# One bias piece stored from the scalar engine's queue, and the bias windows loaded by four transfers of 96 rows

## The chip, the cores and the metric

The kernel runs on eight cores of one Trainium2 chip. Each core has its own four sequences and all the weights; the cores exchange nothing. The metric is the device time of the slowest core in microseconds (us). Engines are named as in the profile: PE is TensorE (PEld its weight loads), DVE is VectorE, ACT is ScalarE, POOL is GpSimd, SP is SyncE, which here only issues DMAs. The three runs before gave 90.53, 90.57 and 89.62 us, median 90.53.

## The reference, cut to what matters

```python
# x: (32, 256, 128), 16 heads of 8; T = 256
rel  = sign(i - j) * log1p(|i - j|)
bias = relu(rel[..., None] * w1 + b1) @ w2 + b2              # (16, T, T), depends on i - j alone
attn = softmax(q @ k.T / sqrt(8) + bias)
x    = layernorm(x + (attn @ v) @ w_out + b_out)
r    = sigmoid(xr @ W_r.T);  k = relu(xk @ W_k.T) ** 2       # xr, xk mix a token with the one before it
out  = layernorm(x + r * (k @ W_v.T))
```

The bias of a head is a table of 511 values, one for each distance i - j. Every 128 x 256 tile of the bias is a sliding window over that table.

## The kernel before, in words

**Work.** A core does 4 sequences of 16 heads. Heads go in pairs: 8 pairs in a sequence. For a pair, `bias(b, p)` puts the bias of both heads into PSUM, `scores(b, j)` adds the products of queries and keys for two pairs (four heads, one `j`), `exp(b, p)` on ACT takes the exponential of a pair (128 x 1024), and `values(b, j)` multiplies the exponentials of four heads with v. After its last heads, a sequence goes through projection, normalisation, the channel mixing and the second normalisation; these parts are laid between the pairs of the next sequence.

**Order.** Every engine runs a list of calls written out by hand, in program order. On PE the part around the change is: the table of the bias, the q and k projections of sequences 0 to 2, `pick_rows`, `project_v(0)`, two `keep_clock` matmuls of zeros, `bias(0, 0)`, `bias(0, 1)`, `scores(0, 0)`, `pick_rows(0, 2)`, `bias(0, 2)`, `bias(0, 3)`, `scores(0, 1)`, `pick_rows(0, 3)`, `values(0, 0)`, `bias(0, 4)`, and so on to `bias(0, 7)`. A wait at the head of PE's list holds everything behind it.

**The bias on its way to the matmul.** The table (as 128 partitions x 128 values, four quadrants of the distances by 32 rows) is split by DVE into three bf16 pieces whose sum is the FP32 value. Each piece (32 KB) is stored to DRAM by one DMA as 32 rows of 512; the DRAM side of that store is a pattern of 4 quadrants x 32 rows x 128 values, the SBUF side is 128 partitions x 128 values. From DRAM, `load_windows` loads into `win`, 96 partitions: piece `i` takes partitions 32i to 32i + 31, and partition s of a piece holds the whole run of values beginning at value s, so that 32 shifted copies lie in 32 partitions. `bias` then multiplies with `three` (three stacked identities), which adds the pieces.

**DMAs.** All DMAs are issued by SP, in this order around the change: three stores of pieces (line 347), 13 window loads (line 352), the load of `x_all`, `store_parts(2)` and `load_rows(2)` (q and k of sequence 2 through DRAM), later the same for sequence 3 and the results. The 13 window loads are: for heads 0 to 3, two loads of 32 rows x 4032 bytes and two of 32 rows x half of that; then three loads of 32 rows x 4032 bytes for each further four heads. `bias(0, p)` waits for the loads of its heads (`win_loaded`, line 1029), and only for b = 0: the windows stay for the other sequences.

**ACT** around the change: `make_pick`, then `high_parts(0)`, `high_parts(1)`, `copy_rows(0, 0)`, ..., `exp(0, 0)`.

Of the kernel before, what the change touches and what calls it, by code (L numbers as in the profile page):

```python
# [13 lines left out]
P = 128  # L14
# [6 lines left out]
NREL = 2 * T  # L21
# [3 lines left out]
QH = 4  # L25
NQ = H // QH
# [8 lines left out]
SHIFTS, PIECES = 32, 3  # L35
BROWS = SHIFTS * PIECES
QUADS = P // SHIFTS
# [5 lines left out]
FFN, WO, MU, BV, BO, WCOLS = 0, 3 * C, 4 * C, 4 * C + 2, 4 * C + 3, 5 * C + 3  # L43

WARM = (512, 256, )
WIN_LOADS = ((2, 4), (4, 6), (6, 8))
MIXED = (0, 1, )

def program(nc, x_tok, xT_in, first_weights, pick_in, weights, rel_weights, bh_in, out_tok):

    pieces_dram = nc.dram_tensor("pieces_dram", (PIECES, SHIFTS, NREL), BF16, kind="Internal")
# [4 lines left out]
    with ctx:  # L56
        def sb(name, shape, dt=FP32):
            return ctx.enter_context(nc.sbuf_tensor(name, shape, dt))
# [4 lines left out]
        def sem(name):  # L63
            return ctx.enter_context(nc.semaphore(name))
# [32 lines left out]
        pieces = sb("pieces", [P, PIECES, NREL // QUADS], BF16)  # L97
        win = sb("win", [BROWS, H * NREL], BF16)
# [91 lines left out]
        pieces_ready = sem("bias_pieces_ready")  # L190
# [8 lines left out]
        hidden_ready = sem("hidden_ready")  # L199
        table_ps = sem("table_in_psum")  # L200
        pieces_stored = [sem(f"bias_piece{i}_stored") for i in range(PIECES)]
        win_loaded = [sem(f"windows_loaded{i}") for i in range(2 + len(WIN_LOADS))]
        warm_done = sem("warm_done")
        w_ps = sem("weights_in_psum")
        w_step = sem("weights_step")
# [69 lines left out]
        DMA = 16  # L275
        FILLS = 2 + B + 2 * B + 1 + 2 + 1
        def done(g, h=0):

            return g + 1 + (h if g == B - 1 else g >= B)

        def tiles_of(g, h):

            return range(h, h + 1) if g == B - 1 else range(NT)
# [35 lines left out]
        @block.sync  # L319
        def _(sp):  # L320
            sp.dma_start(rel_w[:], rel_weights).then_inc(ld_rel, DMA)
            sp.dma_start(w_first[:, 0:2 * C], first_weights[:, 0:2 * C]).then_inc(ld_qk, DMA)
            sp.dma_start(xT[:, 0, :], xT_in[:, 0, :]).then_inc(xT_first_loaded, DMA)
            sp.dma_start(w_first[:, 2 * C:], first_weights[:, 2 * C:]).then_inc(ld_v, DMA)
            sp.dma_start(xT[:, 1:, :], xT_in[:, 1:, :]).then_inc(xT_rest_loaded, DMA)
            sp.dma_start(w_all[:], weights).then_inc(ld, DMA)

            def store_parts(b):

                sp.wait_ge(lo_ready, b * 2 + 2)  # L330
                sp.dma_start(bass.AP(parts_dram[0][b - SPREAD], 0, [[PRODUCTS * T, P], [PART * T, PRODUCTS // PART], [1, PART * T]]),
                             parts[0][b][:].rearrange("p u t -> p (u t)").bitcast(FP32)[:, None, :].to_broadcast([P, PRODUCTS // PART, PART * T])
                             ).then_inc(parts_stored[0][b - SPREAD], DMA)
                for part in range(PART):
                    sp.dma_start(bass.AP(parts_dram[1][b - SPREAD], part * PRODUCTS // PART * T, [[PRODUCTS * T, P], [T, PRODUCTS // PART], [1, T]]),
                                 parts[1][b][:, part, None, :].bitcast(FP32).to_broadcast([P, PRODUCTS // PART, T])).then_inc(parts_stored[1][b - SPREAD], DMA)

            def load_rows(b):

                for c in range(2):  # L340
                    sp.wait_ge(parts_stored[c][b - SPREAD], DMA * (1 + c))
                    sp.dma_start(qk_rows[b][:, c], bass.AP(parts_dram[c][b - SPREAD], 0, [[T, P], [P * T, NQ], [1, T]])).then_inc(rows_loaded[b - SPREAD], DMA)

            def store_piece(i):

                sp.wait_ge(pieces_ready, i + 1)
                sp.dma_start(bass.AP(pieces_dram, i * SHIFTS * NREL, [[P, QUADS], [NREL, SHIFTS], [1, NREL // QUADS]]), pieces[:, i, :]).then_inc(pieces_stored[i], DMA)

            def load_windows(i, first, last, loaded):

                sp.wait_ge(pieces_stored[i], DMA)
                sp.dma_start(win[i * SHIFTS:(i + 1) * SHIFTS, 2 * first * NREL:2 * last * NREL - SHIFTS],
                             bass.AP(pieces_dram, (i * SHIFTS + 2 * first) * NREL, [[1, SHIFTS], [1, 2 * (last - first) * NREL - SHIFTS]])).then_inc(win_loaded[loaded], DMA)

            def store(g, h=0):

                if g < B - 1:
                    sp.wait_ge(x2_by_act, g + 1)
                else:
                    sp.wait_ge(x2_by_dve, done(g, h) - B + 1)  # L360
                first, last = tiles_of(g, h)[0], tiles_of(g, h)[-1] + 1
                sp.dma_start(out_tok[:, g % B * NT + first:g % B * NT + last, :], x2[g % 2][:, first:last, :]).then_inc(out_stored[g % 2], DMA)


            store_piece(0)
            store_piece(1)
            store_piece(2)
            load_windows(0, 0, 2, 0)
            load_windows(1, 0, 2, 0)
            load_windows(2, 0, 1, 0)  # L370
            load_windows(2, 1, 2, 1)
            for n, (first, last) in enumerate(WIN_LOADS):
                for i in range(PIECES):
                    load_windows(i, first, last, 2 + n)
            sp.dma_start(x_all[:], x_tok).then_inc(x_loaded, DMA)
            store_parts(2)
            load_rows(2)
            store_parts(3)
            load_rows(3)
            store(0)  # L380
            store(1)
            store(2)
            store(3, 0)
            store(3, 1)

            sp.wait_ge(verdict_ready, 1)
            doubt = sp.value_load(verdict[0:1, 0:1])
            for i in range(2):
                sp.wait_ge(out_stored[i], DMA * stores(i, B))
            with sp.If(doubt < P):  # L390
                sp.dma_start(bh[:], bh_in).then_inc(g_loaded, DMA)
                sp.wait_ge(g_table_ready, 1)
                sp.dma_start(g_table_dram.ap(), g_table).then_inc(g_table_stored, DMA)
                sp.wait_ge(g_table_stored, DMA)
                for a in range(NT):

                    sp.dma_start(g_bias[:, :, a, :],
                                 bass.AP(g_table_dram, T - a * P - P + 1, [[1, P], [NREL, H], [1, T]])).then_inc(g_loaded, DMA)
                for b in range(B):
                    store(B + b)  # L400
                for i in range(2):
                    sp.wait_ge(out_stored[i], DMA * stores(i, 2 * B))
# [93 lines left out]
        def _(act):  # L496
# [10 lines left out]
            def make_pick():  # L507

                act.wait_ge(blocks_made, P // SHIFTS)
                act.wait_ge(pick_cleared, 1)  # L510
                for c in range(2):
                    for part in range(PART):
                        by_product = pick[:, c, part, :].rearrange("p (i a b) -> p i a b", a=PART, b=PART)
                        of_part = by_product[:, :, part, :] if c else by_product[:, :, :, part]
                        nc.scalar.activation(of_part, block32[:, :, None].to_broadcast([P, SHIFTS, PART]), ACT.Copy).then_inc(pick_ready, 1)

            def high_parts(b):

                act.wait_ge(qk_ps, b + 1)
                act.wait_ge(biases_scaled, 1)  # L520
                for c in range(2):
                    nc.scalar.activation(flipped(c, parts[c][b][:, 0, :]), tiles(qk_bank[b][:, c * T:(c + 1) * T]), ACT.Identity, bias=bqk[:, c:c + 1]).then_inc(hi_ready, 1)  # L522
# [57 lines left out]
                nc.scalar.activation(th[g % 2][:, queries(g, h)], behind(g, h)[3][:, queries(g, h)], ACT.Tanh, scale=0.5).then_inc(th_ready, 1)  # L580

            make_pick()
            high_parts(0)
            high_parts(1)
            copy_rows(0, 0)
# [369 lines left out]
        def _(pe):  # L955
# [68 lines left out]
            def bias(b, p):  # L1024

                e, n = p % 2, b * PAIRS + p
                if b == 0:
                    pe.wait_ge(win_loaded[0] if p == 0 else win_loaded[1 + p // 2], DMA if p == 1 else DMA * PIECES)
                if n == 0:
                    pe.wait_ge(three_made, 1)  # L1030
                elif n == 1:

                    pe.wait_ge(table_shifted, 1)
                    pe.wait_ge(lo_ready, 2 * 2)
                else:

                    pe.wait_ge(exp_ready, n - 1)
                for h in range(2):
                    for q in range(P // SHIFTS):
                        nc.tensor.matmul(score[e][q * SHIFTS:(q + 1) * SHIFTS, h * NT * T:(h + 1) * NT * T], three[:, :], window(2 * p + h, q),  # L1040
                                         start=True, stop=False, tile_position=(0, q * SHIFTS))
# [324 lines left out]
```

## Time and profile before

| | us |
|---|---|
| median of 3 runs (range) | 90.53 (89.62 to 90.57) |
| the profiled execution's own time | 90.53 |
| its span (first to last instruction, slowest core, core 5) | 88.7 |
| spans of the eight cores | 86.0 to 88.7 |
| busy on core 5: PE / ACT / DVE / POOL | 77.2 / 55.0 / 31.7 / 18.6 |
| share of PE in the chain of work that ended last | 68% |

The span is the time between the first and the last instruction on a core, and the time of a run is longer than it by what lies around the program, here 90.53 - 88.7 = 1.8 us. The chain of work is followed back from the last instruction, at each step to what released it. The clock column is the granted clock of PE as a share of full speed. The share of DMA is the mean over the core's 16 DMA engines, so that 1.00 means all sixteen are moving packets (a packet that overlaps two stretches can push one of them above 1).

### The profile page before, as it was taken

The numbers are of one execution on the slowest core, as the hardware profiler recorded it, in microseconds if no ns is written. First come the engines' busy times: TensorE is split into PE (matmuls) and PEld (weight loads), VectorE is DVE, ScalarE is ACT, GpSimd is POOL, SyncE is SP. The second block draws the span as 40 slices with busy tenths as digits, with TensorE's granted clock in tenths as the row PEclk, the third lists the DMA queues.
The fourth block names the chain that finished last, engine by engine and source line by source line (L and its number), as shares of the span: only waits on it lengthen the run. The fifth ranks groups of instructions, "written<-read, shape, count | busy, mean of one in ns | idle before, by whom it ended". The sixth has DMA issues, their size and how long they took to land.

```text
span 88.7 us, 2125 instructions; the slowest of 8 cores (86.0 to 88.7 us)
## 1 busy us (share of the span) xinstructions
PE 77.2 (87%) x836; PEld 45.1 (51%) x836; DVE 31.7 (36%) x133; ACT 55.0 (62%) x93; POOL 18.6 (21%) x59
## 2 busy tenths in 40 slices
PE   6999998699999999999999999999999739988100
PEld 3278774264466665455434557435447328876000
DVE  4153569000003103008307005917004954488710
ACT  6861683782866679578488768388987312376300
POOL 5726940000000290000320000431000330223400
PEclk9999999975999999999999999999999995699996
DMA  0895469999278000001959500000020000001030
GB/s 2 166 127 202 91 219 206 171 272 384 93 192 272 17 0 0 7 0 56 355 85 268 198 0 7 0 4 0 0 67 0 0 0 0 0 0 59 31 100 6
DMA packets 6405, 8.11 MB, mean 91 GB/s; under 512 B 984, under 2 KB 5144, under 8 KB 6392
## 3 DMA queue, kind: packets, MB, share of 16 engines
q1 hardware_dynamic: 6392, 7.94, 33.1%
q8 instruction: 7, 0.11, 0.5%
q14 instruction: 6, 0.05, 0.2%
HBM read 5.22 MB, written 2.72 MB: 90 GB/s over the span
## 4 chain that ended last, share of the span: by engine, by line
PE 68%; DVE 13%; ACT 10%; issue 3%; POOL 2%; DVEq 0%; ACTq 0%
PE score L1040 16%; PE bank L1068 12%; PE score L1053 8%; ACT p_all L534 6%; PE bank L989 4%; PE score L962 4%; PE bank L1003 3%; DVE st L757 3%; PE bank L1014 2%; PE bank L1102 2%; PE bank L1081 2%; DVE x L772 2%; PE bank L1091 2%; DVE mv L763 2%; POOL rstd L470 2%
## 5 line engine op out<-in xcount | busy, mean ns | idle before, releaser
L534 ACT ACTIVATE p_all<-score 128x1024 f32<-128x1024 f32 x32 | 31.0, 1021 | 14.3 <-PE score L1053 14.3
L1040 PE MATMUL score<-win,three 96*32 96x512 bf16 x256 | 18.5, 397 | 1.4 <-ACT p_all L534 1.3
L1068 PE MATMUL bank<-p_all,v_aug 128*32 128x256 f32 x256 | 17.6, 395 | 0.0
L470 POOL TENSOR_TENSOR rstd<-var,neghalf 128x2 f32<-128x2 f32 (+1 forms) x10 | 6.5, 649 | 39.0 <-DVE var L766 39.0
L1040 PEld LDWEIGHTS score<-win,three 96*32 96x32 bf16 x256 | 6.1, 99 | 9.9 <-issue 4.2
L1068 PEld LDWEIGHTS bank<-p_all,v_aug 128*32 128x32 f32 x256 | 6.8, 110 | 5.4 <-issue 1.2
L1053 PEld LDWEIGHTS score<-qk_rows 32*128 32x128 f32 x128 | 5.0, 190 | 7.2 <-issue 5.5
L1053 PE MATMUL score<-qk_rows 32*128 32x256 f32 x128 | 8.3, 336 | 0.0
L455 POOL TENSOR_TENSOR xb<-x_all,bo_row 128x256 f32<-128x256 f32 x4 | 2.8, 730 | 18.1 <-DVE bo_row L740 18.1
L725 DVE COPY v_aug<-bank 128x128 f32<-128x128 f32 x8 | 1.8, 284 | 12.2 <-PE bank L1014 12.2
L786 DVE TENSOR_TENSOR x<-bank,xb 128x256 f32<-128x256 f32 x3 | 1.3, 425 | 11.8 <-PE bank L1102 11.8
L527 ACT ACTIVATE qk_rows<-bank 128x512 fp32r<-128x512 f32 x8 | 4.7, 604 | 0.7 <-PE bank L1003 0.7
L435 POOL MEMSET v_aug<- 128x1024 f32 x4 | 3.6, 956 | 2.4 <-DVE pieces L704 2.4
L962 PE MATMUL score<-const-float32-0.0 128*128 128x256 f32 x10 | 4.1, 518 | 0.0
L989 PE MATMUL bank<-xT,w_first 128*128 128x256 f32 x12 | 4.1, 473 | 0.0
L714 DVE SCALAR_TENSOR_TENSOR q_parts<-bank,w_first,q_parts 128x256 fp32r<-128x256 f32 x3 | 1.4, 481 | 6.9 <-ACT k_parts L522 6.9
L958 PE MATMUL score<-const-float32-0.0 128*128 128x512 f32 (+1 forms) x4 | 2.9, 877 | 0.8 <-PEq L1360 0.8
L802 DVE SCALAR_TENSOR_TENSOR xT<-xT,w_all,x1T 128x256 f32<-128x256 f32 x4 | 1.8, 481 | 4.9 <-POOL xT L464 4.9
L522 ACT ACTIVATE q_parts<-bank,w_first 128x256 fp32r<-128x256 f32 x3 | 1.4, 477 | 3.0 <-PE bank L989 3.0
L989 PEld LDWEIGHTS bank<-xT,w_first 128*128 128x128 f32 x12 | 2.8, 239 | 0.9 <-issue 0.4
L542 ACT ACTIVATE num<-bank 128x512 f32<-128x512 f32 (+1 forms) x5 | 2.5, 519 | 1.2 <-PE bank L1068 1.2
L1003 PE MATMUL bank<-q_parts,pick 32*128 32x256 f32 x16 | 3.1, 302 | 0.0
(139 smaller groups left out, 111.1 us busy)
## 6 DMA issues: line engine op xcount, KB each, us to landing
win<-pieces_dram SPq DMA_DIRECT2D x11, 126.0 KB, 3.2
q_parts_dram<-q_parts SPq DMA_DIRECT2D x2, 512.0 KB, 5.7
k_parts_dram<-k_parts SPq DMA_DIRECT2D x4, 256.0 KB, 5.4
qk_rows<-q_parts_dram SPq DMA_DIRECT2D x2, 512.0 KB, 4.9
qk_rows<-k_parts_dram SPq DMA_DIRECT2D x2, 512.0 KB, 5.1
x_all<-x_tok SPq DMA_DIRECT2D x1, 512.0 KB, 5.7
xT<-xT_in SPq DMA_DIRECT2D x1, 384.0 KB, 5.8
out<-x SPq DMA_DIRECT2D x3, 128.0 KB, 1.7
```

The costliest lines, as they stand in the source:

```text
L435: pool.memset(v_aug[b][:], 0.0).then_inc(fills_made, 1)
L455: pool.tensor_tensor(xb[:, b * NT:(b + 1) * NT, :], x_all[:, b * NT:(b + 1) * NT, :], bo_row[:, None, :].to_broadcast([P, NT, C]), ALU.add ...
L470: pool.tensor_tensor(rstd[i][g % 2][:, us], var[i][g % 2][:, us], neghalf[:, us], ALU.pow).then_inc(rstd_ready[i], 1)
L527: nc.scalar.activation(qk_rows[b][:, :, j, :].bitcast(FP32R), pick_bank[j % 2][:].rearrange("p (c t) -> p c t", c=2), ACT.Copy).then_inc(r ...
L534: nc.scalar.activation(p_pair(b, p).rearrange("p h a t -> p (h a t)"), score[p % 2][:], ACT.Exp).then_inc(exp_ready, 1)
L958: nc.tensor.matmul(bank[0][:, 0:columns], zeros[:, 0:P], zeros[:, 0:columns], start=True, stop=True)
L962: nc.tensor.matmul(free[:, 0:T], zeros[:, 0:P], zeros[:, 0:T], start=True, stop=True)
L989: m = nc.tensor.matmul(qk_bank[b][:, c * T:(c + 1) * T], wqkv[:, c * C:(c + 1) * C], xT[:, b, :], start=True, stop=True)
L1003: m = nc.tensor.matmul(pick_bank[j % 2][:, c * T:(c + 1) * T], pick[r:r + QH * DH, c, part, :], parts[c][b][r:r + QH * DH, part, :], start ...
L1040: nc.tensor.matmul(score[e][q * SHIFTS:(q + 1) * SHIFTS, h * NT * T:(h + 1) * NT * T], three[:, :], window(2 * p + h, q), start=True, stop ...
L1053: m = nc.tensor.matmul(score[e][:, (h * NT + a) * T:(h * NT + a + 1) * T], qk_rows[b][r:r + ROWS, 1, j, a * P:(a + 1) * P].bitcast(FP32R), ...
L1068: m = nc.tensor.matmul(value_bank[g * VC:(g + 1) * VC, c * T:(c + 1) * T], v_aug[b][:, a, j * QH + g, :], p_all[b % 2][:, j * QH + g, a, : ...
```

## The change

The first window set needs three pieces; the change touches how pieces are stored and how windows are loaded.

- The store of the second piece (`store_piece(1)`) goes from SP's list to ACT's, between `make_pick` and `high_parts(0)`. It is the same DMA, issued by ACT. The stores of the pieces 0 and 2 stay on SP.
- The 13 window loads become 4, one for each four heads. Each waits for all three pieces, and loads 96 rows of 4032 bytes. Its DRAM side is a pattern of 3 pieces x 32 shifts x 2016 values, its SBUF side 96 partitions x 2016 values. The bytes loaded are nearly the same.
- `bias(0, p)` waits for the one load of its four heads.

```diff
-            def load_windows(i, first, last, loaded):
-
-                sp.wait_ge(pieces_stored[i], DMA)
-                sp.dma_start(win[i * SHIFTS:(i + 1) * SHIFTS, 2 * first * NREL:2 * last * NREL - SHIFTS],
-                             bass.AP(pieces_dram, (i * SHIFTS + 2 * first) * NREL, [[1, SHIFTS], [1, 2 * (last - first) * NREL - SHIFTS]])).then_inc(win_loaded[loaded], DMA)
+            def load_windows(j):
+
+                for i in range(PIECES):
+                    sp.wait_ge(pieces_stored[i], DMA)
+                sp.dma_start(win[:, QH * j * NREL:QH * (j + 1) * NREL - SHIFTS],
+                             bass.AP(pieces_dram, QH * j * NREL, [[SHIFTS * NREL, PIECES], [1, SHIFTS], [1, QH * NREL - SHIFTS]])).then_inc(win_loaded[j], DMA)
...
             store_piece(0)
-            store_piece(1)
             store_piece(2)
-            load_windows(0, 0, 2, 0)
-            load_windows(1, 0, 2, 0)
-            load_windows(2, 0, 1, 0)
-            load_windows(2, 1, 2, 1)
-            for n, (first, last) in enumerate(WIN_LOADS):
-                for i in range(PIECES):
-                    load_windows(i, first, last, 2 + n)
+            load_windows(0)
+            load_windows(1)
+            load_windows(2)
+            load_windows(3)
             sp.dma_start(x_all[:], x_tok).then_inc(x_loaded, DMA)
...
+            def store_piece(i):
+
+                act.wait_ge(pieces_ready, i + 1)
+                act.dma_start(bass.AP(pieces_dram, i * SHIFTS * NREL, [[P, QUADS], [NREL, SHIFTS], [1, NREL // QUADS]]), pieces[:, i, :]).then_inc(pieces_stored[i], DMA)
+
...
             make_pick()
+            store_piece(1)
             high_parts(0)
...
                 if b == 0:
-                    pe.wait_ge(win_loaded[0] if p == 0 else win_loaded[1 + p // 2], DMA if p == 1 else DMA * PIECES)
+                    pe.wait_ge(win_loaded[p // 2], DMA)
```

## Rows read from the trace of the kernel before

**Rows 1.** Spans and clocks by core: core, us from first to last instruction, mean granted clock.

```profile
core 0: 86.7 us, clock 0.986
core 1: 87.1 us, clock 0.987
...
core 5: 88.7 us, clock 0.952
...
core 7: 86.0 us, clock 0.963
```

**Rows 2.** Chain of waits, core 5: start us, us, what.

```profile
11.42 1.09 PE bank L1014 x8
12.51 0.87 PE score L962 x4
13.38 0.98 PE score L1040 x16
...
14.85 1.93 ACT p_all L534 x2
```

**Rows 3.** Timeline, DVE and ACT, core 5: start us, us, engine line op.

```profile
7.07 0.29 DVE L704 TENSOR_TENSOR pieces<-table,pieces 128x128 bf16<-128x128 f32 x1
...
8.60 0.48 ACT L522 ACTIVATE q_parts<-bank,w_first 128x256 fp32r<-128x256 f32 x1 [2.81 <-PE bank L989]
```

**Rows 4.** Timeline of SP, core 5 (the first line asks 7.6:8.4 alone).

```profile
7.09 1.10 SPq L347 DMA_DIRECT2D pieces_dram<-pieces  x2
...
9.10 5.87 SPq L352 DMA_DIRECT2D win<-pieces_dram  x13
15.02 0.42 SPq L375 DMA_DIRECT2D x_all<-x_tok  x1
...
24.78 0.36 SPq L342 DMA_DIRECT2D qk_rows<-k_parts_dram  x1
```

**Rows 5.** One window load of line 352, core 5: duration ns, start, then its landing.

```profile
L352 SPq DMA_DIRECT2D win<-pieces_dram x1: 336/336/336, 10.0 to 10.0; - x1
...
DMA to landing us min/median/max: 2.7/2.7/2.7
```

**Rows 6.** DMA issues of the page: KB each, us to landing.

```profile
win<-pieces_dram SPq DMA_DIRECT2D x11, 126.0 KB, 3.2
...
x_all<-x_tok SPq DMA_DIRECT2D x1, 512.0 KB, 5.7
```

**Rows 7.** Stretches, core 0: from:to, length, clock, DMA share, GB/s.

```profile
7.75:8.25 0.50, 1.00 0.26 59
8.25:8.75 0.50, 1.00 0.29 65
8.75:9.25 0.50, 1.00 0.26 58
...
10.50:10.75 0.25, 1.00 0.74 306
...
19.00:20.00 1.00, 1.00 1.00 391
```

**Rows 8.** Timeline of PE, core 5: the bias matmuls of sequence 0.

```profile
13.31 1.05 PE L1040 MATMUL score<-win,three 96*32 96x512 bf16 x16
...
19.77 1.95 PE L1040 MATMUL score<-win,three 96*32 96x512 bf16 x16
...
23.64 0.62 PE L1040 MATMUL score<-win,three 96*32 96x512 bf16 x8
24.49 0.62 PE L1040 MATMUL score<-win,three 96*32 96x512 bf16 x8 [0.23 <-ACT p_all L534]
```

**Rows 9.** The same on core 0, the pairs 0 and 1, and the pair 6.

```profile
13.69 1.05 PE L1040 MATMUL score<-win,three 96*32 96x512 bf16 x16
...
22.80 0.62 PE L1040 MATMUL score<-win,three 96*32 96x512 bf16 x8
```

**Rows 10.** The same on core 7, the pairs 0 and 1.

```profile
12.71 1.05 PE L1040 MATMUL score<-win,three 96*32 96x512 bf16 x16 [0.79 <-DMA win<-pieces_dram]
```

**Rows 11.** Timelines of POOL and PE, core 5: first users of x_all and of sequence 2's rows.

```profile
30.43 2.79 POOL L455 TENSOR_TENSOR xb<-x_all,bo_row 128x256 f32<-128x256 f32 x4 [18.15 <-DVE bo_row L740]
...
42.77 0.51 PE L1053 MATMUL score<-qk_rows 32*128 32x256 f32 x8
```

**Rows 12.** Stretches, core 5: PE, PEld, DVE, ACT, POOL busy, clock, DMA share, GB/s.

```profile
15.30:18.70 3.40, 2.40 (x36) 1.32 (x40) 0.03 (x1) 2.66 (x4) 0.00 (x0) 1.00 0.90 153
18.70:22.10 3.40, 3.40 (x40) 1.46 (x33) 0.00 (x0) 1.73 (x3) 0.00 (x0) 0.50 1.02 380
```

More of the change, by code:

```diff
@@ L45 @@
 WARM = (512, 256, )
-WIN_LOADS = ((2, 4), (4, 6), (6, 8))
 MIXED = (0, 1, )
@@ L201, in program @@
         pieces_stored = [sem(f"bias_piece{i}_stored") for i in range(PIECES)]
-        win_loaded = [sem(f"windows_loaded{i}") for i in range(2 + len(WIN_LOADS))]
+        win_loaded = [sem(f"windows_loaded{i}") for i in range(NQ)]
         warm_done = sem("warm_done")
```

## The prediction

> **What bounds the kernel now.** I read the cores first: spans of 86.0 to 88.7 us, the slowest core 5 at a clock of 0.952 where cores 0 and 1 have 0.986 [rows 1]. The profiled execution took 90.53 us, which is also the median of the runs; 1.8 us of it lie around core 5's span, and my sum is made against core 5. Then the chain of waits around the change: PE runs from `project_v` through the zero matmuls of `keep_clock` straight into the first bias matmuls, and from there the chain passes between PE and ACT's exponentials [rows 2]. The windows do not stand in it: before the first bias matmul on core 5 no DMA is named [rows 8]. How near they are is told by core 7, which comes to that point at 12.71 us, sooner than the others, and has waited 0.79 us for a window load there [rows 10]. So what this change must not do is deliver the windows later than PE wants them: 13.31 us on core 5, 13.69 on core 0 [rows 8, 9]. Whatever PE waits there goes to the end nearly in full, as all that follows is released by PE or by exponentials of PE's scores.
>
> **The stores.** In the list of SP, the second and third stores begin at 7.09 and take 1.10 us together, so the third begins at about 7.66 [rows 4]. The last piece is ready at 7.07 + 0.29 = 7.36 [rows 3]. Without the second store ahead of it, the third can begin at about 7.4, 0.25 us sooner. On ACT, the second store's issue takes some 0.55 us, half of that 1.10, from about 7.1 on; ACT's next work is at 8.60 after 2.81 us of idling [rows 3], so it is hidden with 0.9 us to spare. If an issue on ACT took over 1.5 us, `high_parts(0)` would be late by the rest; nothing shows that. The piece that lands last decides: the window load of the third piece was issued at 10.02 when it waited for it [rows 5], so all pieces have landed at 10.0 - 0.25, about 9.8 us.
>
> **The loads removed.** Thirteen issues fill SP from 9.10 to 14.97 [rows 4]; four take some 1.7 us and end near 11.5. The load of `x_all` is then issued at 11.5 in place of 15.02, and the parts of sequence 2 when DVE has them ready. Nobody waits for either: the first users are at 30.43 and 42.77 [rows 11]. The freed issue time is worth nothing.
>
> **The loads added.** Here is the decision. A load of 32 rows x 4032 bytes, 126 KB [rows 6], uses all sixteen DMA engines: with such loads the share rises to 0.74 in a quarter microsecond and 1.00 later, while the three piece stores before them keep the share at 0.26, 0.29 and 0.26, which is 4 engines of 16, for 1.5 us on end [rows 7]. Their SBUF side has 128 partitions, their DRAM side counts 4 quadrants in its outermost place; the loads count 32 in both. The row thus says that a transfer is cut along the outermost count, the smaller of the two sides, and not along its partitions. The new load counts 3 pieces in the DRAM side's outermost place and 96 partitions in SBUF. Cut the same way it runs on 3 engines.
>
> The Trainium skill, page "DMA: Bandwidth & Descriptors", section "Why a DMA increments its semaphore by 16 and not by 1", says that the number of engines is the largest one up to 16 that divides the slowest dimension of both sides: 4 for the stores, with which the trace's 0.26 to 0.29 agrees, and 3 for the new loads. It also says that a transfer of the sync or scalar queue takes the lowest-numbered engines, so that all four loads would share the same three; no row shows that.
>
> One engine's rate: 306 GB/s at a share of 0.74 is 306 / (0.74 x 16) = 25.8 GB/s, and 391 / 16 = 24.4 GB/s when all cores load at full share [rows 7]. With three engines a core the memory is lightly loaded, so I take 25.8. A new load is 96 x 4032 = 387 KB, 129 KB an engine, 5.0 us. Its fixed part: a 126 KB load landed 2.7 us after its issue [rows 5], of which 8.1 KB an engine are 0.3 us, so 2.4 us. The fixed part counts once, the four loads being issued well before their turn. If all four use the same engines they land at
> 9.8 + 2.4 + 5.0 = 17.2, then 22.2, 27.2 and 32.2 us.
> PE wants the first at 13.31 and waits 3.9 us. It waits again at pairs 2, 4 and 6, for its work between these is about 3 us against 5.0 us a load. Pair 6 stood at 23.64 [rows 8] and cannot start before 32.2: **8.6 us later**. That is the whole sum of the four waits, not to be added to them. From it goes 0.4 us: pairs 6 and 7 start 0.85 us apart before, with a wait for an exponential in between [rows 8], which will long be done, so they start about 0.44 apart. Core 0 gives nearly the same end: with its pair 6 at 22.80 [rows 9] it is 9 us late on 86.7.
>
> Covers: `x_all` and the parts of sequence 2 sit behind the windows on those three engines. `x_all` (512 KB) and the stores of the parts (1 MB) bring 96 KB an engine, 3.7 us, so the parts have landed by about 37 us; their rows are two loads of the size of `x_all`, which takes 5.7 us [rows 6], so they are in by about 45 to 48. Sequence 2's first scores move from 42.77 [rows 11] to about 51, 3 us after that; `xb`, from 30.43 to about 39, has `x_all` by 35. Without these margins the rest would come on top.
>
> **The clock.** On core 5, PE was busy for 2.40 of 3.40 us before 18.70 and then ran at 0.50 clock, the 1.2 GHz level, until 22.10 [rows 12]. Core 5 was 0.38 us ahead of core 0 at the first bias matmul and 0.84 us behind it at pair 6 [rows 8, 9]: such a stretch costs 1.2 us. Between the window loads PE will now be busy only 3 of 5 us, so the clock will fall on most cores; what falls before 32 us is hidden in the waits, what reaches beyond costs up to 1.2 us for each such stretch. I put 0.5 us.
>
> Sum: 90.53 + 8.6 - 0.4 + 0.5 = 99.2 us.
>
> **Rivals.**
> First, three engines, but others for each load, so that the loads run beside each other. All are then in by about 19 us, the first at 17.2; the delay is 17.2 - 13.31 = 3.9 us and the time 94.4. For it: nothing in the rows says which engines a transfer takes. Against it: share 0.26 to 0.29 with three stores in flight, issued 0.5 us apart, never shows two of them beside each other on different engines [rows 7].
>
> Second, on the other side, not slower: a load is cut along its destination, or along partitions, and takes all sixteen. Then it moves 24 KB an engine in 0.9 us and lands at 9.8 + 2.4 + 0.9 = 13.1, before 13.31: time 90.4. It decides at one point, PE's first wait, and is hidden while the landing stays below 13.3. The stores' destination is the DRAM side, with 4 quadrants, so cutting by destination would fit their share too; that is what speaks for it. The new load's destination has 96 partitions. The Trainium skill, same page, section "Rules for kernel authors", advises to coalesce many small transfers into one large, as those under 64 KB pay mostly overhead; it would make this the rule that counts, with 90.4 us.
>
> Third, sixteen engines, but slowed by all cores loading at once: window loads among the 13 landed after 3.2 us as a median [rows 6], and a load three times as big would come 1 to 1.5 us late: 91.6 us.
>
> **How the numbers follow.** Same three engines: 0.84. Three changing engines: 0.05, 94.4. Sixteen, hidden: 0.07, 90.4. Sixteen, late: 0.04, 91.6. The bounds within the likeliest: at 24.4 GB/s an engine the loads take 1.2 us longer in all, two more stretches at half clock bring 2.4 us: 102.8. Without core 5's slow stretches the slowest core would be core 1 with 87.1, some 1.6 us less, and a fixed part shorter by 1 us brings 96.6. So 99.2, range 96.4 to 103.0, which holds nearly all of the first case and leaves out the others. A difference of 1% is about what this kernel's measurement can tell from none. Slower by over 1%: the first two cases, and most of the last, 0.92; within 1%: 0.06; faster: 0.02, for the store 0.25 us sooner and an SP free sooner, with core 7's wait [rows 10] as the only place that could use it.
>
> **What would show it.** DMA share near 3/16 = 0.19 and some 75 to 80 GB/s from about 12 us on, in place of 0.7 to 1; the four loads landing 5 us apart, the last near 32; PE waiting for `win` four times, about 3.9, 2.3, 2 and 2 us; ACT's idle time growing by the same; clock levels of 0.5 between 14 and 35 us. Wrong would be: a share near 1 with landings near 13 us (second rival), landings all within 2 us of each other near 18 (first rival), or a sequence 2 whose scores wait for their rows.

## The result and the profile after

The changed kernel takes 103.32 us as the median of 12 runs (101.59 to 108.52), against 90.52 us before (89.62 to 92.8, also 12). The ratio is 1.133 with a 95% interval of 1.125 to 1.141, which is 102.6 us on 90.5; the median over all runs lies above that because some executions of both kernels are disturbed by a lower clock of one die, and the ratio leaves these out. The profiled execution took 101.65 us, its slowest core (core 2) 99.9 us, so 1.8 us lie around the span as before. The forecast was 99.2 us with a range of 96.4 to 103.0. The kernel became slower by 12 us where 8.7 were forecast: the direction and the mechanism are the forecast ones, and the size lies near the upper end of the range.

The timeline of SP in the changed kernel, core 2 (start us, us, queue, line, operation, out<-in, count), against [rows 4]:

```profile
6.41 1.51 SPq L346 DMA_DIRECT2D pieces_dram<-pieces  x2
9.79 4.17 SPq L352 DMA_DIRECT2D win<-pieces_dram  x4
14.02 6.07 SPq L371 DMA_DIRECT2D x_all<-x_tok  x1
20.14 0.58 SPq L330 DMA_DIRECT2D q_parts_dram<-q_parts  x1
20.77 7.54 SPq L334 DMA_DIRECT2D k_parts_dram<-k_parts  x2
```

The first window load is issued at 9.79, where 9.8 was forecast. The first three issues take 0.78, 0.71 and 0.69 us and the fourth 1.68, against 0.34 us for a load of 32 rows [rows 5], and the single issue of `x_all` behind them holds SP for 6.07 us. The stretches of DMA on the same core (from:to, length, clock, share of the 16 engines, GB/s):

```profile
13.00:14.00 1.00, 1.00 0.20 73
14.00:15.00 1.00, 1.00 0.19 60
15.00:16.00 1.00, 0.90 0.20 60
16.00:17.00 1.00, 0.50 0.19 52
17.00:19.00 2.00, 0.50 0.18 69
```

Three engines of sixteen are 0.19. That is the share for as long as nothing but windows moves, where it was 0.74 to 1.00 before [rows 7]. The timeline of PE, the bias matmuls of sequence 0, core 0, against [rows 9]:

```profile
18.92 1.90 PE L1042 MATMUL score<-win,three 96*32 96x512 bf16 x16 [5.48 <-DMA win<-pieces_dram]
25.39 1.90 PE L1042 MATMUL score<-win,three 96*32 96x512 bf16 x16 [2.99 <-DMA win<-pieces_dram]
30.51 1.93 PE L1042 MATMUL score<-win,three 96*32 96x512 bf16 x16
35.32 1.05 PE L1042 MATMUL score<-win,three 96*32 96x512 bf16 x16 [0.93 <-DMA win<-pieces_dram]
39.37 1.05 PE L1042 MATMUL score<-win,three 96*32 96x512 bf16 x16
```

These are the pairs 0, 2, 4, 6 of sequence 0 and the first of sequence 1. Pair 6 starts at 35.32 where it started at 22.80: 12.5 us later, and core 0's span went from 86.7 to 98.8, 12.1 us. All of the loss is made before pair 6; the rest of the kernel gives 0.4 us back. The chain of waits of core 2 (start us, us, what) names one thing for the whole stretch:

```profile
7.38 2.32 DMA pieces_dram<-pieces
...
12.29 22.76 DMA win<-pieces_dram
35.05 0.04 issue
35.09 1.05 PE score L1042 x16
```

The fourth load is issued at 12.29 and lands at 35.05. The landing records of that core have the four loads at 19.1, 25.1, 30.1 and 35.05. Each window load has three parts there, one for each engine (those of the first landed at 18.0, 18.7 and 19.1). The load of `x_all` has sixteen: thirteen had landed by 24.9 us, and the last three came at 35.0, 35.6 and 36.3, with the fourth window load and behind it. It landed 22.3 us after its issue, where it took 5.7 before [rows 6].

### The profile page after: what moved, and what is told of

The parts are those of the page before. It is cut to its first block, busy times and chain, and to the rows that moved or that the text cites. A ratio compares the mean times of both kernels' runs of the same rounds, so it can differ in the third digit from the quotient of the medians.

```text
span 99.9 us, 2120 instructions; the slowest of 8 cores (97.6 to 99.9 us)
## 1 busy us (share of the span) xinstructions
PE 80.7 (81%) x836; PEld 46.6 (47%) x836; DVE 31.7 (32%) x133; ACT 54.9 (55%) x93; POOL 18.7 (19%) x59
## 4 chain that ended last, share of the span: by engine, by line
PE 46%; DMA 25%; DVE 13%; ACT 5%; issue 3%; SPq 2%; POOL 1%; DVEq 0%; ACTq 0%
DMA win<-pieces_dram 23%; PE score L1042 11%; PE bank L1070 9%; PE score L1055 5%; DVE st L759 2%; DMA pieces_dram<-pieces 2%; SPq L352 2%; PE bank L1104 2%; PE bank L1005 2%; PE bank L1083 2%; DVE x L774 2%; PE bank L1093 2%; DVE mv L765 1%; POOL rstd L466 1%; PE bank L1138 1%
## 5 line engine op out<-in xcount | busy, mean ns | idle before, releaser
L1042 PE MATMUL score<-win,three 96*32 96x512 bf16 x256 | 19.8, 428 | 8.8 <-DMA win<-pieces_dram 8.7
L1055 PE MATMUL score<-qk_rows 32*128 32x256 f32 x128 | 9.0, 359 | 0.0
L1005 PE MATMUL bank<-q_parts,pick 32*128 32x256 f32 x16 | 3.6, 340 | 0.0
L1005 PE MATMUL bank<-k_parts,pick 32*128 32x256 f32 x16 | 3.2, 309 | 0.0
## 6 DMA issues: line engine op xcount, KB each, us to landing
x_all<-x_tok SPq DMA_DIRECT2D x1, 512.0 KB, 22.3
```

What stands on the lines that cost most here:

```text
L1005: m = nc.tensor.matmul(pick_bank[j % 2][:, c * T:(c + 1) * T], pick[r:r + QH * DH, c, part, :], parts[c][b][r:r + QH * DH, part, :], start ...
L1055: m = nc.tensor.matmul(score[e][:, (h * NT + a) * T:(h * NT + a + 1) * T], qk_rows[b][r:r + ROWS, 1, j, a * P:(a + 1) * P].bitcast(FP32R), ...
```

## The experiments

The theory: a DMA is cut over as many engines as the outermost counts of both sides allow, here 3, and the four loads queue on the same three. The rivals: the ACT-issued store has a part; a large transfer is late by its size and its one wait, whatever the engines; the fallen clock costs what the forecast lacks. Each experiment's median is set beside the runs of the kernel before in the same series. There were three series, in which the kernel before took 90.54 us (90.04 to 93.77), 92.85 (89.78 to 93.36) and 92.92 (90.52 to 93.79), so a microsecond between medians says little by itself, and the traces carry more.

**The store alone.** The kernel before with `store_piece(1)` moved to ACT, the 13 loads kept.

> Only the second piece's store goes to ACT; the 13 window loads stay. Theory (three DMA engines pace the loads): the store is worth nothing, time within 0.5% of the kernel before, ACT idle before 8.60 unchanged, third piece's loads issued about 0.25 us sooner. Rival (the store from ACT's queue lands late or holds ACT): the loads of the second piece are issued later than 9.6 us, the first bias matmul later than 13.7, time 1 to 3 us longer.

Measured: 90.55 us (90.34 to 93.49) against 90.54 (90.04 to 93.77). ACT's timeline on core 2:

```profile
5.10 0.68 ACT L514 ACTIVATE pick<-block 128x64 fp32r<-128x64 f32 x4
7.06 1.09 ACTq L519 DMA_DIRECT2D pieces_dram<-pieces  x1
8.60 0.47 ACT L526 ACTIVATE q_parts<-bank,w_first 128x256 fp32r<-128x256 f32 x1 [2.82 <-PE bank L994]
```

The issue took 1.09 us, twice what it was on SP, and still ended 0.45 us before ACT was needed. ACT works on at 8.60 as before [rows 3]. The third store was issued at 7.38 us on that core in place of 7.65, but it landed at 9.65 where it had landed at 9.68: the expected quarter of a microsecond did not reach the loads. The store's move is worth nothing and costs nothing that these runs can tell.

**The loads alone.** The changed kernel with all three stores on SP.

```diff
             store_piece(0)
+            store_piece(1)
             store_piece(2)
...
             make_pick()
-            store_piece(1)
```

> Only the loads change; all three stores stay on SP. Theory (three DMA engines): the same time as the changed kernel within 0.5 us (ratio to before 1.12 to 1.14), the DMA share about 0.19 between 13 and 19 us, the last window landing at about 35 us. Rival (the store on ACT has part in the loss): clearly less than the changed kernel's, ratio below 1.10.

Measured: 102.95 us (101.65 to 103.24), ratio to before 1.131 (1.122 to 1.141). The whole loss is in the loads, and the last window landed at 34.99 on core 4, the slowest, as expected. The share of DMA missed: it was 0.47 on that core, not 0.19.

```profile
13.00:19.00 6.00, 0.85 0.47 131
```

Here the issue of `x_all` took 0.46 us and did not stick, so `x_all` moved beside the first window load. That load then took 10.1 us (median of the eight cores) and the second 5.0, against 9.3 and 6.0 in the changed kernel, where `x_all` moved beside the second.

**Sixteen engines for the same transfers.** Only the order of the 96 rows is another, so that the DRAM pattern counts 32 outermost.

```diff
-  [[SHIFTS * NREL, PIECES], [1, SHIFTS], [1, QH * NREL - SHIFTS]]
+  [[1, SHIFTS], [SHIFTS * NREL, PIECES], [1, QH * NREL - SHIFTS]]
...
-            pool.tensor_copy(three[:], block32[0:BROWS, :]).then_inc(three_made, 1)
+            pool.memset(three[:], 1.0) ...      # then two affine_selects: ones where 0 <= p - 3c <= 2
```

> The four loads of 96 rows stay, with the same bytes, but the rows are ordered shift by shift: the DRAM pattern is 32 shifts x 3 pieces x 2016 values, partition 3s + i holds shift s of piece i, and the matrix of identities is built to match (two more POOL instructions while POOL waits). Theory (the outermost count sets the engines): 16 engines, share near 1 from about 11.3 us, the first windows land by 13.1 to 13.5 us, time within 1% of the kernel before. Rival (one large transfer that waits for all three pieces and lands as a whole is late by its size): the first windows land after 15 us and the time stays above before by more than 3%.

Measured: 94.07 us (93.12 to 96.58) against 90.54 (90.04 to 93.77). The 12 us are down to 3.5 with the same four transfers, waits and bytes, and the share of DMA on core 0 is what the theory asks:

```profile
12.00:13.00 1.00, 1.00 0.69 246
13.00:14.00 1.00, 1.00 1.08 351
```

But the expectation of "within 1%" missed. The first load was issued at 9.96 on core 0 and its landing is this, where a load of 32 rows on that core landed in 3.2 us:

```profile
L352 SPq DMA_DIRECT2D win<-pieces_dram x1: 637/637/637, 10.0 to 10.0; - x1
...
DMA to landing us min/median/max: 4.4/4.4/4.4
```

So PE waits for it at pair 0 on core 0:

```profile
14.40 1.05 PE L1048 MATMUL score<-win,three 96*32 96x512 bf16 x16 [1.51 <-DMA win<-pieces_dram]
```

What that leads to stands in the cores of that execution:

```profile
core 0: 91.4 us, clock 0.916
core 1: 87.1 us, clock 0.990
core 2: 90.3 us, clock 0.952
core 3: 87.2 us, clock 0.987
```

Cores 1 and 3 did not wait, keep the clock and need no more time than before. The other six waited 0.6 to 1.5 us, and on all of them the clock fell between 18.1 and 20.5 us. On cores 0 and 2 it is at half from 18.1 to 24.9 and from 20.2 to 23.6, and they need 3 to 4 us more than cores 1 and 3. The rival's landing "after 15 us" came on cores 5 and 7 alone (15.3), but its direction is right: here coalescing made the first landing later, and the fallen clock made the loss larger.

**Only the first load on three engines.** Heads 0 to 3 by one new transfer, the others by nine loads of 32 rows, with the second store on ACT.

> Only heads 0 to 3 are loaded by the new transfer with 3 pieces outermost; heads 4 to 15 keep nine loads of 32 rows; the second store is on ACT. Theory (three engines for the one load, and the others share all sixteen): the first windows land at 17.2 to 19.1 us, PE waits 3.6 to 5.5 us once, then no wait over 0.5 us for windows; time 94 to 96.5 us. If the half clock costs beyond the wait, up to 1.2 us more. Rival (the later loads queue behind each other anyway): as late as the changed kernel, 102 us.

Measured: 104.54 us (103.74 to 105.23), against 90.54 for the kernel before. Both forecasts missed on how: the later loads were not late, the first one was. It is issued at 9.73 on core 2 and PE starts like this:

```profile
23.35 1.90 PE L1045 MATMUL score<-win,three 96*32 96x512 bf16 x16 [9.78 <-DMA win<-pieces_dram]
```

With all sixteen engines busy (share 1.05 and 182 GB/s from 16 to 18 us) the one load took 13.6 us on this core and 12.3 on core 0, against 9.3 in the changed kernel: beside full traffic a transfer on three engines was slower than at the head of a queue of its like. On core 0, pair 0 starts at 22.07 and pair 6 at 34.78, that is 8.4 and then 12.0 us later than before: 3.6 us are lost between the two without a wait for windows, at half clock (from 16.0 to 33.1 us). It is what the half clock cost there, where no load covered it.

**One load at a time.** The changed kernel, each load issued after the one before has landed, `x_all` last.

```diff
+                if j:
+                    sp.wait_ge(win_loaded[j - 1], DMA)
                 sp.dma_start(win[:, QH * j * NREL:QH * (j + 1) * NREL - SHIFTS],
```

> The changed kernel, but each window load is issued when the one before has landed, and x_all only after the fourth. This measures one load alone: the prediction took 2.4 us fixed and 5.0 us at 25.8 GB/s for each of 3 engines, 7.4 us. Theory A (the first load's 9.3 us came from what was issued behind it): the first lands 7.4 us after its issue, at 17.2, the others at 24.6, 32.0 and 39.4, PE's pair 6 starts at about 39.5, and the time is about 106 us. Theory B (the early loads are slow by themselves, whatever is queued): the first still takes 9 us or more and lands at 19, time about 108 us.

Measured: 119.69 us (118.82 to 123.59), against 92.85 for the kernel before. The issues on core 2, each released by the landing before it:

```profile
9.72 0.78 SPq L354 DMA_DIRECT2D win<-pieces_dram  x1
...
18.99 0.71 SPq L354 DMA_DIRECT2D win<-pieces_dram  x1
...
28.73 0.69 SPq L354 DMA_DIRECT2D win<-pieces_dram  x1
...
38.82 0.68 SPq L354 DMA_DIRECT2D win<-pieces_dram  x1
48.08 0.34 SPq L374 DMA_DIRECT2D x_all<-x_tok  x1
```

One load by itself takes 9.3 to 10.1 us from issue to the next issue on this core, and 8.1 to 10.5 on all eight, not 7.4: theory B was right about the first, and had not seen that the others, by themselves, would be as slow (its 108 us missed as did A's 106). Where the time is, in stretches of that run, core 2:

```profile
22.00:24.00 2.00, 0.50 0.19 67
24.00:26.00 2.00, 0.50 0.20 65
```

The second load runs at 65 to 67 GB/s on its three engines, some 22 GB/s each, with nothing else in flight.

**x_all held back.** The changed kernel with `sp.wait_ge(win_loaded[3], DMA)` ahead of the load of `x_all`.

> The changed kernel, but SP waits for the fourth window load before it issues x_all and what follows. Theory A (x_all and the stores of the parts, moving beside them from 20 to 25 us, slow the second load; 6.0 us in place of 5.0): the second load lands 5 us after the first, the fourth about 1 us sooner than 35, at 34; time 0.5 to 1 us less than the changed kernel, 102, as long as sequence 2's rows, which are issued later, are in by PE's first use of them at about 55. Theory B (nothing of that matters): landings and time unchanged.

Measured: 102.18 us (101.05 to 102.81). That is inside the range of the changed kernel's own runs, so the landings have to tell. Core 1, whose bias matmuls begin within 0.04 us of the changed kernel's on core 2 (19.18, then 25.16):

```profile
19.14 1.90 PE L1043 MATMUL score<-win,three 96*32 96x512 bf16 x16 [5.12 <-DMA win<-pieces_dram]
24.29 1.90 PE L1043 MATMUL score<-win,three 96*32 96x512 bf16 x16 [1.67 <-DMA win<-pieces_dram]
29.41 1.93 PE L1043 MATMUL score<-win,three 96*32 96x512 bf16 x16
34.55 1.93 PE L1043 MATMUL score<-win,three 96*32 96x512 bf16 x16
```

The second landing comes 5.1 us after the first in place of 6.0, the fourth at 34.2: theory A, on this core. Over the eight cores the median of that gap fell from 6.0 to 5.1 us, but three cores still had 5.7 to 6.2, and from the first issue to the fourth landing it took 24.8 us in place of 25.1. The other traffic thus costs the load beside it some 0.9 us, and the whole row of four only some 0.3. And pairs 4 and 6 on core 1 have no wait for a load any more: they follow 5.1 us apart, which is PE's own work at half clock. On core 2 the queued loads move at 79 GB/s from 19 to 24 us (share 0.19), 26 GB/s an engine.

**Zeros in the waits.** Matmuls of zeros in PE's waits, to hold the clock.

```diff
             keep_clock(bank[1])
+            for n in range(10):
+                keep_clock(bank[n % 2])
             bias(0, 0)
...
+            pe.wait_ge(lo_ready, 2 * 3)
+            for n in range(4):
+                keep_clock(bank[5])
             bias(0, 2)                       # the same loop ahead of bias(0, 4) and bias(0, 6)
```

> The changed kernel with matmuls of zeros in PE's waits for the windows: ten more before pair 0, four before each of the pairs 2, 4 and 6 (into a bank that nobody reads then). Theory (the landing of the fourth load sets the time and the half clock until 33 us is hidden in the waits): the clock stays at 1.00 on most cores, the fourth load still lands at 35, pair 6 starts at 35 and the time is that of the changed kernel within 0.7 us. Rival (the half clock is what costs the 3 us over the forecast): 100 us or less.

Measured: 104.93 us (103.5 to 105.77), outside both expectations. The clock fell all the same on all cores, later and for a shorter time. Where it was at half, the zeros took 3.1 us in place of 2.0, so that on core 2 pair 6 started at 38.07, 2.9 us after its windows had landed (35.18): on six cores the zeros were in the way themselves, and these cores tell nothing. On cores 1 and 5 the clock was back for good from 24.4 and 25.7 us on, until 87 us or later:

```profile
34.88 1.05 PE L1042 MATMUL score<-win,three 96*32 96x512 bf16 x16
36.52 1.05 PE L1042 MATMUL score<-win,three 96*32 96x512 bf16 x16
```

These are their pairs 6. The fourth loads had landed at 34.83 and 36.48, so pair 6 followed the landing at once. Core 1 had a span of 98.4 us, against 99.1 in the changed kernel, with a fourth landing 0.9 us sooner. Those two cores speak for the theory: full clock before the landing bought nothing.

**Only the last load on three engines.** The kernel before with the store on ACT and heads 12 to 15 by the new transfer.

> The kernel before with the second store on ACT and only the heads 12 to 15 loaded by the transfer with 3 pieces outermost, issued after the nine other loads at about 13.5. At the prediction's sizes (2.4 + 5.0 us) it lands at 21 and is hidden before pair 6 at 22.8: time within 1% of before. At the size of one load beside full traffic (13.6 us for the load of the first heads with the others behind it) it lands at about 27 and the time is 3 to 5 us longer, 94 to 96.

Measured: 94.14 us (94.07 to 94.82), against 92.92 (90.52 to 93.79) for the kernel before. The load was issued at 13.51 on core 2 and landed at 24.5, and on the eight cores at 23.3 to 24.5, between the two sizes expected. On core 6 it was waited for:

```profile
24.58 1.05 PE L1047 MATMUL score<-win,three 96*32 96x512 bf16 x16 [1.60 <-DMA win<-pieces_dram]
```

That core was the slowest (92.4 us), and its clock was at half for 6.8 us from 26.3 on. Six cores had their clock fall before, at 17.4 to 18.7 us, on three of them for 10.2 us, and these three had spans of 91.1 to 91.8 with no wait for the load. Which of the two set the median was not separated.

**The first group by piece.** As the kernel with the shift outermost, but heads 0 to 3 by four loads of 32 rows into every third partition.

> As the kernel with the shift outermost (16 engines), but the first four heads are loaded piece by piece as before, by four loads of 32 rows; only the other three groups are loads of 96 rows. Theory (what cost 3.5 us there is the first group's landing 1.2 us later, with the clock falling after PE's wait): PE does not wait for windows, time within 1% of before, 90.5. Rival (large loads cost by themselves, by contention with the rest): 93 to 94 us again.

Measured: 92.69 us (90.61 to 93.25) against 92.85 (89.78 to 93.36) for the kernel before in this series: no difference seen, though both spread too widely to exclude 1%. That PE would not wait for windows held on three of the eight cores. Cores 0 and 1 waited for the first group, and four cores waited 1.1 to 1.6 us for the second. On core 0, the slowest of that execution, it was

```profile
13.89 1.05 PE L1055 MATMUL score<-win,three 96*32 96x512 bf16 x16 [1.40 <-DMA win<-pieces_dram]
```

and its clock fell at 17.5 us for 6.8 us (span 90.7). Core 3 waited 1.59 us at pair 2 and kept the clock. So the time agrees with the theory, but the reason given for it holds in part only. Large loads on sixteen engines are no gain, and no clear loss once the first group comes by small ones.

**Fewer zeros ahead of the first bias matmul.** The store on ACT, the two `keep_clock` calls before `bias(0, 0)` taken out.

> The kernel before with the second store on ACT and without the two matmuls of zeros that stand just ahead of the first bias matmul; the 13 loads stay. If their 1.0 us is in the way, the first bias matmul starts with its windows at about 12.7 in place of 13.3 to 13.7 and the time falls by 0.5 to 0.9 us. Rival (the idle time before it lets the clock fall on more cores): at least as slow as before, 91 to 92 us.

Measured: 92.16 us (91.86 to 93.31) in the same series, against 92.85 (89.78 to 93.36) for the kernel before. No run came near the 89.6 to 90.0 of the first expectation, and the time is within the rival's 91 to 92; by the medians it is not slower than before. The trace shows both effects. Six cores had spans of 84.6 to 86.0 us, about 1 us better than before, and two had their clock fall at 18.8 and 17.8 us, for 3.4 and 10.2 us:

```profile
core 3: 89.1 us, clock 0.950
core 4: 91.5 us, clock 0.914
```

**One matmul of zeros at pair 2.** The kernel before with the store on ACT, plus:

```diff
+            pe.wait_ge(lo_ready, 2 * 3)
+            keep_clock(bank[5])
             bias(0, 2)
```

> The kernel before with the second store on ACT, and one matmul of zeros (0.5 us) in the 0.7 us in which PE waits for the exponential ahead of pair 2. Theory (cores whose clock falls at 18 to 20 us, as core 5 did, set the time, 1.2 us above the others): no core falls there and the time is 0.5 to 1.3 us under before. Rival (the fall does not hang on so little): same as before.

Measured: 89.51 us (88.63 to 89.93), every run under every run of the kernel before in the series (92.92, 90.52 to 93.79). Against the usual 90.5 of before it is some 1%, which is little: the fastest run of before in any series was 89.62. In the 0.7 us in which PE waited for ACT it now does this, core 5:

```profile
16.13 0.70 PE L967 MATMUL bank<-const-float32-0.0 128*128 128x256 f32 x2
16.93 0.61 PE L1045 MATMUL score<-win,three 96*32 96x512 bf16 x8
```

and the stretches that stand in [rows 12] for the kernel before are now

```profile
15.30:18.70 3.40, 3.01 (x38) 1.61 (x39) 0.93 (x5) 2.43 (x3) 0.00 (x0) 1.00 0.70 155
18.70:22.10 3.40, 3.18 (x54) 1.79 (x47) 0.00 (x0) 2.43 (x3) 0.00 (x0) 1.00 1.01 355
```

No core of the profiled execution had its clock fall before 71.9 us, where core 5 had before, at 18.7. The other seven had kept it before too. The mean clock of a core was 0.953 or more in all six runs, where the kernel before in the series went down to 0.91.

**The same, with the two calls before the first bias matmul taken out.**

> As the one before, and without the two matmuls of zeros ahead of the first bias matmul. The kernel without them had undisturbed cores at 84.6 to 86 us (86 to 87 before) and others up to 91.5 with the clock fallen. Theory: with the one at pair 2 fewer cores fall, time 89 to 90. Rival: the clock falls all the same, 92 us as without.

Measured: 90.23 us (89.23 to 95.61), slightly over the 89 to 90 of the theory. The profiled execution had no early fall on any core and spans of 85.1 to 87.9 us, but the runs spread more; it is not better than the one before.

## Why the prediction was right, and where it was not

**The engines.** Right, and it carried the whole forecast. Share 0.19 for 0.74 to 1.00, landings 5 us apart in steady state (30.1 to 35.05), and the same transfers with 32 outermost back at a share of 0.69 and above. The prediction had only the stores to read this from [rows 7]; there the smaller count stood on the destination's side, here on the source's, so both sides count. The Trainium skill's rule in "DMA: Bandwidth & Descriptors", section "Why a DMA increments its semaphore by 16 and not by 1" (the largest number up to 16 that divides both slowest dimensions), fits the three cases of this study: 4, 3 and 16. Taking simply the smaller outermost count, up to 16, would fit them as well; no run here tells the two apart. That the four loads share one set of engines follows from landings that queue, and from the three parts of `x_all` that landed behind the fourth; the first rival, 94.4 us, is out.

**The stores.** Right that they are worth nothing, and that nothing lies on ACT's path. That the first load was issued at 9.79 where 9.8 was forecast is luck: the third store was issued 0.27 us sooner on core 2 and landed at 9.70 where it had landed at 9.68 before, and the 10.0 from which the 0.25 us were taken is core 5's, later than most. The issue on ACT was under-sized, 1.09 us for 0.55, inside its cover.

**The size of a load: the step that failed.** The sum said 2.4 us fixed and four times 5.0, landing at 32.2. On core 2 it is 35.05 - 9.79 = 25.3 us in place of 22.4. The first load took 9.3 us in place of 7.4, the second 6.0 in place of 5.0, the other two 5.0 as forecast. The surplus of the second is the traffic of `x_all` beside it, but that is the small part: with `x_all` held back, the four loads still took 24.8 us, as a median over the cores. The large part, over 2 us, is the load that starts on idle engines. It is not a matter of what is queued behind it, as a load alone takes as long each time. Nothing moved on core 2 from 10 to 11 us and little up to 12 (shares 0.00 and 0.13), and then the stream ran at 52 to 73 GB/s until 19 us, 17 to 24 GB/s an engine, while queued loads behind it reach 26. So the stream was mis-sized, more than the fixed part. The rate of 25.8 GB/s an engine was read from a quarter microsecond of small loads and the fixed part from a load of two rows an engine [rows 5, 7], and both were carried to a load of 32 rows an engine. Why a load that starts on idle engines is slower than one that follows another stays open; no run told it apart.

The 2.9 us by which the last landing was late, less the 0.5 us put for the clock, are the 2.4 us between 99.2 and the 101.65 of the profiled execution. The rest up to 102.6 lies in executions that have no trace.

**The waits.** Forecast 3.9, 2.3, 2 and 2 us, found on core 0: 5.48, 2.99, none, 0.93 (at pair 4 only the weight load waited, 0.50 us, while PE was still busy). PE's work between two waits had been taken as 3 us at full clock. At half clock it is 5.1 us (25.39 to 30.51), as long as a load. The sum didn't hang on this, since it went by the last landing. The 0.4 us that pairs 6 and 7 were to give back came: the two stand as one run of 1.05 us at 35.32.

**The clock.** Half a microsecond was put for it beyond the waits. On core 0 there was nothing of it: the clock was at half from 18.8 to 32.5 us and came back before the last landing at 35.3. It is hidden by a narrow margin: with `x_all` held back, PE was already the later of the two by 0.3 us, and where the later loads were fast it cost 3.6 us. Core 2 ran another 3.4 us at half clock from 84.1 us on, as core 5 had from 73.3 on before.

**The covers.** The rows of sequence 2 were in at 44.5 us on core 2, first needed at 53.8, and `x_all` was in at 36.3, first needed at 41.5: held. The issues were mis-sized: the four took 4.17 us in place of 1.7, so `x_all` was issued at 14.02 and not at 11.5. What had not been forecast at all is that an issue can stick: `x_all` 6.07 and the two stores of k 7.54 us in SP's list. Nothing urgent stood behind them.

**The rivals.** The second, sixteen engines and 90.4 us, was priced too low. It rested on a large load's fixed part being that of a small one; with sixteen engines the same load landed in 4.4 us in place of 3.3, and the kernel took 94.07, also past the third rival's 91.6. The Trainium skill's same page advises, in "Rules for kernel authors", to coalesce many small transfers into one large, as those under 64 KB are mostly overhead. It had little to act on here: eleven of the thirteen loads merged were already of 126 KB, and merging them cost 3.5 us even on sixteen engines. What counted was the time to the first use, not the bytes a second.

## What to carry to other kernels

Look at the outermost count of both sides of a DMA before its bytes: a piece or quadrant index of 3 or 4 there confines the transfer to 3 or 4 engines, and the trace tells it by a DMA share of 0.19 or 0.25. Put a count of 16 or a multiple (32 here) outermost, even if the rows must be renumbered. And for the first data that PE waits for, small transfers in the order of need can land sooner than one large (3.2 us against 4.4 here); a microsecond lost there can cost three by the clock, as it did with the shift outermost.

## What had not been expected of the hardware

- A transfer of 387 KB on 3 engines took 12.3 and 13.6 us beside full traffic, 8.1 to 10.5 alone, and 5.0 queued behind its like.
- The issue of a 96-row load took 0.54 to 0.64 us with 16 engines (core 0) and 0.69 to 0.78 with 3 (0.34 for 32 rows), and a single issue behind queued work 6.07 us.
- With one pair of matmuls of 0.7 us in a gap of PE at 16 us, no core's clock fell before 71.9 us in the profiled execution, where one core's had fallen at 18.7, and the kernel took some 1% less.
